# Layer 0 of a graph transformer: eight half slots of projections ahead of the first slot, later mix phases ten half slots forward

### Which function is being tuned?

```python
xn = _layernorm(x, axis=-1)
x = x + _L0_gnn_ref(xn, ...) + _L0_mix_ref(xn[None], ...)[0]

def _L0_gnn_ref(x, Wv, bv, wq, bq, wk, bk, src, dst):    # 3125 nodes, 50000 edges sorted by dst
    h = x @ Wv + bv
    q = h @ wq + bq
    k = h @ wk + bk
    e = q[src] + k[dst]
    c = jnp.where(e > 0, e, NEG_SLOPE * e)
    m = jax.ops.segment_max(c, dst, num_segments=n)
    ex = jnp.exp(c - m[dst])
    s = jax.ops.segment_sum(ex, dst, num_segments=n)
    attn = ex / s[dst]
    return jax.ops.segment_sum(h[src] * attn[:, None], dst, num_segments=n)

def _L0_mix_ref(x, Wqkv, ln1_g, ln1_b, W1, b1, W2, b2, ln2_g, ln2_b):
    q, k, v = jnp.split(jnp.einsum('nfc,oc->nfo', x, Wqkv), 3, axis=-1)     # then 8 heads of 32
    q = jax.nn.elu(q) + 1.0
    k = jax.nn.elu(k) + 1.0
    kv = jnp.einsum('nshd,nshm->nhmd', k, v)
    ksum = jnp.sum(k, axis=1)
    z = 1.0 / (jnp.einsum('nlhd,nhd->nlh', q, ksum) + EPS_ATTN)
    t = jnp.einsum('nlhd,nhmd,nlh->nlhm', q, kv, z).reshape(n, f, c)
    x1 = layer_norm(t + x, ln1_g, ln1_b)
    h = jax.nn.gelu(jnp.einsum('nfc,oc->nfo', x1, W1) + b1, approximate=False)
    y = jnp.einsum('nfc,oc->nfo', h, W2) + b2
    return layer_norm(y + x1, ln2_g, ln2_b)
```

### What was edited?

The 25 projections begin at half slot -8 instead of 2, so eight half slots of the mix run ahead of slot 0, with the key dots spread among them on VectorE, which now write to another buffer. Queries, MLP and final stage begin ten half slots earlier. The edge sums are cleared in slot 1 instead of at the start, and the zeros that open the sums on TensorE come from a small buffer. The loads of the row-end keys are issued after the first one-hot rows and the normalisation weights, and the comparison of them moves into slot 0.

```diff
--- before.py
+++ after.py
@@ -2105,7 +2105,8 @@
     ON_ACT0 = 4
     WEIGH, SUM = 5, 6
     SLOTS0 = GROUPS + SUM
-    PROJECT, QUERY, MLP, FINAL = 2, 31, 88, 146
+    EARLY = 8
+    PROJECT, QUERY, MLP, FINAL = -EARLY, 21, 78, 136
     with Phase(nc, "score_mix_sum") as ph:
         ph.for_gathers(*[f"gathered{h}" for h in range(LANES)])
         ps = S.ps
@@ -2174,11 +2175,6 @@
         @block.sync
         def _(sp):
             sp.dma_start(Wqkv[:, :, :], A["WqkvT"].rearrange("(c p) n -> p c n", p=P)).then_inc(ph["qkv_in"], 16)
-            for m, o in enumerate((0, P, 1, P + 1)):
-                sp.dma_start(row_keys[m // 2][:, m % 2, :], bass.AP(S.key_dram.tensor, o, [[STEPS * P, 1], [P, STEPS]]),
-                             allow_slow_non_contiguous=True
-                             ).then_inc(ph["row_keys_in"], 16)
-
             def chunk_keys(c):
                 if c >= 2:
                     sp.wait_ge(ph["cuts_made"], c - 1)
@@ -2196,6 +2192,11 @@
             for m, src in enumerate(("ln1_g", "ln1_b", "ln2_g", "ln2_b")):
                 sp.dma_start(rows[:, m, :], bcast(A[src])).then_inc(ph["rows_in"], 16)
             sp.dma_start(b2[:, :], bcast(A["mb2"])).then_inc(ph["rows_in"], 16)
+            for m, o in enumerate((0, P, 1, P + 1)):
+                sp.dma_start(row_keys[m // 2][:, m % 2, :], bass.AP(S.key_dram.tensor, o, [[STEPS * P, 1], [P, STEPS]]),
+                             allow_slow_non_contiguous=True
+                             ).then_inc(ph["row_keys_in"], 16)
+
             for g in range(3, GROUPS):
                 if g % CHUNK == 3:
                     chunk_keys(g // CHUNK)
@@ -2315,6 +2316,8 @@
                 a.activation(powers[0:STEPS_C, :], shifted[0:STEPS_C, :], ACT.Exp).then_inc(ph["exps"], 1)
 
             act.wait_ge(ph["ones_made"], 1)
+            for u in range(-EARLY, 0):
+                mix(u)
             for s in range(SLOTS0):
                 if s == WEIGH - 1:
                     act.wait_ge(ph["prepared"], 1)
@@ -2609,35 +2612,47 @@
                 moments(tile(u, MLP + 5, 2), S.ln2_mv)
                 final_b(tile(u, FINAL))
 
-            v.memset(S.acc[:, :, :], 0.0).then_inc(ph["zeros_made"], 1)
-            onehot(0)
-            onehot(1)
-            v.memset(vf[:, :, :, P:P + 1], 1.0).then_inc(ph["ones_made"], 1)
-            for t in range(NODE_TILES):
-                if t >= 2:
-                    dve.wait_ge(ph["k_dotted"], t - 1)
-                v.tensor_tensor_reduce(out=kf[:, t % 2, :], in0=S.QF[:, t, :], in1=S.uqk[:, 1, 0:D], scale=1.0,
+            def k_dot(t):
+                if t >= 3:
+                    dve.wait_ge(ph["k_dotted"], t - 2)
+                v.tensor_tensor_reduce(out=xr[:, t % 3, :], in0=S.QF[:, t, :], in1=S.uqk[:, 1, 0:D], scale=1.0,
                                        scalar=0.0, op0=ALU.mult, op1=ALU.add, accum_out=S.qk[:, 1, t:t + 1]
                                        ).then_inc(ph["k_dotted"], 1)
+
+            def row_cuts():
+                dve.wait_ge(ph["row_keys_in"], 64)
+                for n in range(2):
+                    own(v.tensor_tensor(row_cut[:, n, :], row_keys[n][:, 0, :], row_keys[n][:, 1, :], ALU.not_equal))
+                own.wait()
+                own(v.tensor_scalar(row_cut[:, :, :], row_cut[:, :, :], -BIG, None, ALU.mult))
+                own.wait()
+                dve.sem_inc(ph["prepared"], 1)
+
+            own(v.memset(kvs[:, :, :], 0.0))
+            own.wait()
+            dve.sem_inc(ph["zeros_made"], 1)
+            v.memset(vf[:, :, :, P:P + 1], 1.0).then_inc(ph["ones_made"], 1)
+            for u in range(-EARLY, 0):
+                for t in range((u + EARLY) * NODE_TILES // EARLY, (u + EARLY + 1) * NODE_TILES // EARLY):
+                    k_dot(t)
+                mix_a(u)
+                mix_b(u)
             dve.wait_ge(ph["k_dotted"], NODE_TILES)
             for m in range(2):
                 own(v.tensor_scalar(S.qk[:, 1, :], S.qk[:, 1, :], S.qk_bias[:, m:m + 1], None, ALU.add))
                 own.wait()
             split_three(v, own, k3, S.qk[:, 1, :])
             dve.sem_inc(ph["k_split"], 1)
+            onehot(0)
+            onehot(1)
             for x in (fwd, bwd, shifted):
                 own(v.memset(x[:, :], 0.0))
             own(v.memset(carry[:, :, :], -BIG))
             dve.wait_ge(ph["firsts_psum"], 1)
             own(v.tensor_scalar(first[:, 0, :], ps[:, 5, 0:CHUNKS], S.iota_col[:, 0:1], None, ALU.is_equal))
-            dve.wait_ge(ph["row_keys_in"], 64)
-            for n in range(2):
-                own(v.tensor_tensor(row_cut[:, n, :], row_keys[n][:, 0, :], row_keys[n][:, 1, :], ALU.not_equal))
             own.wait()
             own(v.tensor_scalar(first[:, 1, :], first[:, 0, :], -1.0, 1.0, ALU.mult, ALU.add))
-            own(v.tensor_scalar(row_cut[:, :, :], row_cut[:, :, :], -BIG, None, ALU.mult))
-            own.wait()
-            dve.sem_inc(ph["prepared"], 1)
+            own.wait()
             for s in range(SLOTS0):
                 onehot(s + 2)
                 if ends_chunk(s):
@@ -2656,6 +2671,11 @@
                 add(s - SUM, 3)
                 mix_b(2 * s + 1)
                 add(s - SUM, 4)
+                if s == 0:
+                    row_cuts()
+                if s == 1:
+                    own(v.memset(S.acc[:, :, :], 0.0))
+                    own.wait()
                 if s % CHUNK == 2 and s < GROUPS:
                     cuts(s // CHUNK)
                 if ends_chunk(s):
@@ -2684,6 +2704,8 @@
                 pe.wait_ge(ph["score_ready"], c + 1)
                 if c:
                     pe.wait_ge(ph["weights_ready"], c)
+                else:
+                    pe.wait_ge(ph["prepared"], 1)
                 tr(ps[0:STEPS_C, 5, 0:P], S.scoreX[:, cols(c)], S.ident[:, :]).then_inc(ph["score_psum"], 1)
 
             def weight_cols(c):
@@ -2843,12 +2865,14 @@
             mm(ps[:, 5, 0:CHUNKS], S.ones[0:1, :], S.relX[0:1, ::STEPS_C], start=True, stop=True
                ).then_inc(ph["firsts_psum"], 1)
             pe.wait_ge(ph["zeros_made"], 1)
-            mm(ps[:, 3, 0:2 * (P + 1)], S.acc[0:1, 0, 0:P], S.acc[0:1, 1:3, :].rearrange("p a n -> p (a n)")[:, 0:2 * (P + 1)],
+            mm(ps[:, 3, 0:2 * (P + 1)], kvs[0:1, 0, 0:P], kvs[0:1, :, :].rearrange("p a n -> p (a n)"),
                start=True, stop=False)
             pe.wait_ge(ph["qkv_in"], 16)
+            for u in range(-EARLY, 0):
+                mix_a(u)
+                mix_b(u)
             pe.wait_ge(ph["k_split"], 1)
             dst_keys(0)
-            pe.wait_ge(ph["prepared"], 1)
             for s in range(SLOTS0):
                 total(s - SUM, 0)
                 mix_a(2 * s)
```

### What does the profiler show before the change?

One profiled execution on the slowest core, in us unless ns is written; L12 is line 12 of the kernel. 1 busy time (PEld: TensorE's weight loads), 2 busy tenths in 40 slices (PEclk: granted clock), 3 DMA queues, 4 the chain that ended last, 5 costly groups with the idle time before them and its releaser, 6 DMA issues. The chain is left out here.

```text
span 2491.0 us, 41817 instructions
## 1 busy us (share of the span) xinstructions
PE 1864.7 (75%) x10078; PEld 1451.7 (58%) x10079; DVE 1408.3 (57%) x4713; ACT 959.1 (39%) x2590; POOL 1124.3 (45%) x1583
## 2 busy tenths in 40 slices
PE   3688887777873799999954745555666469978996
PEld 2356655555552799999922534333444357757873
DVE  6568886666666411111135478777776677773533
ACT  2465655555433133323301222121222169945440
POOL 1767776556300111111153347777777558830000
PEclk7898888887686699999955877567666579989995
DMA  5645444334204455555422347888888679940001
GB/s 141 160 109 139 124 128 104 103 105 109 62 1 134 161 185 182 177 189 173 167 76 70 108 156 239 221 229 224 230 235 234 169 217 281 283 127 1 1 1 52
DMA packets 248808, 361.80 MB, mean 145 GB/s; under 512 B 36630, under 2 KB 203568, under 8 KB 248684
## 3 DMA queue, kind: packets, MB, share of 16 engines
q1 hardware_dynamic: 139000, 173.01, 22.4%
q0 software_dynamic: 45408, 124.48, 19.8%
q10 hardware_dynamic: 64276, 62.81, 7.4%
HBM read 284.30 MB, written 75.90 MB: 145 GB/s over the span
## 5 line engine op out<-in xcount | busy, mean ns | idle before, releaser
L2222 POOL DMA_INDIRECT re_mix_sum_xn_of_sources<-h_table,src_by_step x420 | 403.0, 960 | 255.3 <-issue 112.6
L507 POOL DMA_INDIRECT score_mix_el_of_sources<-el_table,score_mix_gather_idx x420 | 411.2, 979 | 117.6 <-issue 115.6
L1706 PE MATMUL ps<-er_parts,score_mix_dst_onehot_T 128*128 x1260 | 272.8, 377 | 168.8 <-DVE score_mix_dots L1618 153.2
L2705 PE MATMUL ps<-re_mix_sum_xn_of_sources,_mix_sum_weighted_onehot 128*128 128x257 f32 x840 | 315.8, 478 | 50.6 <-DVE edge_sums L2447 46.5
L1706 PEld LDWEIGHTS ps<-er_parts,score_mix_dst_onehot_T 128*128 128x128 bf16 x1260 | 133.1, 122 | 228.7 <-issue 184.9
L1535 ACT ACTIVATE ps<-ps 128x1280 f32<-128x1280 f32 x84 | 102.6, 1222 | 417.5 <-DVE ps L1609 417.5
L2447 DVE TENSOR_TENSOR edge_sums<-edge_sums,ps 128x257 f32 x399 | 166.7, 418 | 167.0 <-PE ps L2705 140.5
L1163 ACT ACTIVATE experts_hidden_T<-ps,experts_g_b_b 128x128 f32<-128x128 f32 x448 | 127.6, 368 | 270.6 <-PE ps L1206 270.6
L2705 PEld LDWEIGHTS ps<-re_mix_sum_xn_of_sources,_mix_sum_weighted_onehot 128*128 128x128 f32 x840 | 159.5, 227 | 104.2 <-DVE edge_sums L2447 81.1
L1206 PEld LDWEIGHTS ps<-experts_xe_T,experts_expert_w 128*128 128x128 f32 x1792 | 210.8, 193 | 5.2 <-ACT experts_hidden_T L1163 1.2
L1206 PE MATMUL ps<-experts_xe_T,experts_expert_w 128*128 128x128 f32 x1792 | 211.4, 277 | 1.8 <-DVE experts_xe_T L1132 1.8
(11 more groups left out here) (466 smaller groups left out, 3416.6 us busy)
## 6 DMA issues: line engine op xcount, KB each, us to landing
experts_expert_w<-in_eW SPq DMA_DIRECT2D x56, 1024.0 KB, 5.0
rows_by_step<-score_mix_el_of_sources ACTq DMA_DIRECT2D x84, 640.0 KB, 4.4
aggregate_step_rows<-rows_by_step SPq DMA_DIRECT2D x84, 640.0 KB, 5.7
score_mix_sum_rel_bcast<-rel_by_step_rows SPq DMA_DIRECT2D x84, 160.0 KB, 3.2
score_mix_rel_bcast<-rel_by_step_rows SPq DMA_DIRECT2D x84, 160.0 KB, 4.5
expert_w<-in_eW SPq DMA_DIRECT2D x8, 1024.0 KB, 11.9
y_by_slot<-experts_y_rows ACTq DMA_DIRECT2D x56, 128.0 KB, 1.7
re_mix_sum_xn_of_sources<-h_table,src_by_step POOLq DMA_INDIRECT x420, 2.9
```

What stands on the lines that cost most here:

```text
L507: nc.gpsimd.indirect_dma_start(got[:, h, j, :], None, table, bass.IndirectOffsetOnAxis(ap=idx[:, h, j:j + 1], axis=0)).then_inc(ph[f"gathe ...
L1706: mm(z(half)[:, j * D:(j + 1) * D], hot_j, S.er3[:, bass.ds(b, 1), m, :].squeeze(1), start=m == 0, stop=m == 2)
L2222: nc.gpsimd.indirect_dma_start(got[:, g % LANES, j, :], None, S.htab_dram, bass.IndirectOffsetOnAxis(ap=S.srcX[:, g * GROUP + j:g * GROUP ...
L2705: mm(ps[:, 6 + m % 2, 0:D + 1], hotw[:, g % 2, j, :], got[:, g % LANES, j, :], start=True, stop=True).then_inc(ph["sums_psum"], 1)
```

### How long did it take before?

| | us |
|---|---|
| median of 3 runs | 2493.8 (2492.87 to 2498.52) |
| the profiled execution | 2492.72, span 2491.0 |
| PE / DVE / ACT / POOL busy | 1864.7 / 1408.3 / 959.1 / 1124.3 |
| gathers of the layer-0 stage, L2222 | 420, 960 ns of POOL each |
| its edge sums on PE, L2705 | 840 instructions, 315.8 busy |

### What did the forecast say?

The prediction saw no work removed, only overlap changed, with gathers the limit at 6.25 us a slot in places. First part about zero, end net -7 us: 2493.8 - 7 = 2487 us, range 2474 to 2496.

### Did it help?

New time over old: 1.0029, so close to no change.

The changed kernel takes 2502.25 us (median of 20 runs, 2488.66 to 2508.52) beside 2495.57 us of the kernel before on the same chips. The ratio is 1.0029, 95% interval 1.0018 to 1.0039: slower by 0.3%, and above the range of the prediction.

A forecast was written before the change was run, and what follows sets the result against it.

The forecast's parts named there:

- Slot 0 begins 5 to 8 us later: Stage start: seven early projections, from weights estimated at 63 us, take some 20 to 24 us, delaying slot 0 by 5 to 8 us.
- The clearing in slot 1 holds VectorE for 5.41 us: Slot 1: clearing the edge sums there holds up VectorE for 5.41 us, and the delay reaches the gathers.
- The first part comes out at about zero, -4 to +5 us: Start and projection slots together: later start, slots given back and warm tensor engine come to about zero, -4 to +5 us.
- a warm TensorE that finishes two more projections per slot in slots 0 to 5: Slots 0 to 5: the warm tensor engine finishes two projections more per slot; no separate size in us was given.
- Four slots with projections fewer give back 3.6 us: Projection slots: four loaded slots fewer, at 0.9 us each, give back 3.6 us.
- At the end three slots lose their mix, 12 us less: After the last gather: three slots lose their mix, 3.9 us each, 12 us less.
- The same work in slots that the gathers pace costs 5 us: End: the mix work moved into three slots paced by gathers costs 1 to 2.5 us each, +5 us.
- -7 was forecast: End of the stage: 12 us less after the last gather and 5 us more in gather-paced slots, net -7 us.
- The strongest way to the other side: Start: late weights and low clock delay slot 6's first sums and the gathers by over 12 us, giving 2500 us.

### Why was the prediction wrong?

The main cause, outright: the kernel became 0.29% slower because two parts of the change cost about 0.3% each, together twice what the early projections bring.

- Clearing the edge sums in slot 1, in the middle of the pipeline, costs 0.27 to 0.31%. With the clearing alone put back at the start, the ratio to the kernel before fell from 1.0029 to 1.0002; with the later phases already back, it fell from 1.0002 to 0.9971.
- Beginning queries, MLP and final stage ten half slots earlier costs 0.27 to 0.31% as well. With these phases alone back at their old places the ratio was 1.0002; with the clearing already at the start, putting them back again gave 0.9971. By medians instead of ratios the split is less even, 0.15 to 0.19% for the clearing and 0.29 to 0.33% for the phases, so which of the two is larger is not settled.
- With both undone, what is left of the change brings 0.29% (ratio 0.9971, 0.9952 to 0.9991): the eight half slots of projections ahead of slot 0, and with them the key dots spread among them, the other order of small loads, the later row-end comparison and the small buffer of zeros. No run had these small changes without the early projections. The trace shows where the gain is made: 3.5 us behind the kernel before at the scores of slot 3, the kernel is 3.9 us ahead at slot 19, and most of that is won in slots 11 to 19 (49.4 us against 54.5), where the kernel before still had projections up to slot 13.

Point by point:

- *Slot 0 begins 5 to 8 us later, since the weights arrive at about 63 us and TensorE is cold.* Too pessimistic. TensorE began on them at 58.49 us, and the destination keys of slot 0 came at 80.47 us instead of 79.10, 1.4 us later.
- *The clearing in slot 1 holds VectorE for 5.41 us.* The mechanism was named and its size missed. VectorE's 5.41 us stopped TensorE for 4.15 us, and the 1.2 GHz behind the gap took 2.4 us more (3.62 and 1.23 us against 1.88 and 0.61): 6.5 us of the tensor engine. A run agrees: from the first destination keys to the scores of slot 3 it took 22.1 us, and 15.7 us with the clearing at the start. With the edge sums cleared twice in slot 1, slot 3 came another 10.6 us later (1.7 us of it a later start of the stage) and the ratio to the kernel before rose from 1.0029 to 1.0045, some 4 us.
- *The first part comes out at about zero, -4 to +5 us.* This step failed. First sums came 11.8 us later, the gathers of the eleventh group stood 10.7 us, and slot 31 was 6.9 us late. The prediction's own terms, a start 5 to 8 us later and 5.41 us of clearing against 3.6 us given back, add to some 7 to 10 us of delay. What brought them to zero was a gain without a size, a warm TensorE that finishes two more projections per slot in slots 0 to 5. There is no such gain: by the code both kernels pass two projections a slot from slot 2 on, and ahead of it the changed kernel passes three more (six instead of three before the scores of slot 3), which cost time. The 11.8 us are 1.4 us of later start, 2.0 us net for these projections (15.7 us against 13.6 from the first destination keys to the scores of slot 3, with the clearing at the start), 6.5 us for the clearing, and 1.9 us between slot 3 and the first sum, where one projection met the low clock again (3.32 us against 1.98).
- *Four slots with projections fewer give back 3.6 us.* With the queries back they do: slots 11 to 19 then took 49.4 and 49.5 us in two kernels. With early queries they took 52.7 to 54.6 us in three, and 50.9 us in the fourth, where the edge sums were cleared twice. Over slots 11 to 31 the two sets are apart, 128.3 and 129.8 us against 132.1 to 134.0. The prediction counted the freed slots as light although the same change filled them with queries. That is the second failed step.
- *At the end three slots lose their mix, 12 us less.* Right in kind: from slot 83 to the next stage three traces with MLP and final stage forward took 33.7 us on average and five with them back 42.6, 8.9 us less.
- *The same work in slots that the gathers pace costs 5 us.* Nearly right in size, 6.7 us (slots 71 to 83: 103.4 against 96.7 us), but it isn't all: slots 31 to 71 took 304.6 against 303.2, 1.4 us more. Together -0.8 us, where -7 was forecast: the third failed step. The slots of the final stage are not paced by gathers: 12 of them took 103.4 us, 8.6 us each, against the 6.25 us of five gathers. Moving them under the gathers buys next to nothing.
- *The strongest way to the other side, first sums over 12 us late and 2500 us.* The numbers are near to what happened, 11.8 us and 2502.25 us, but that is luck: the delay came by the clearing and full slots and not by late weights, and the place of the later phases cost as much again. All outcomes slower by over 0.2% had been given a chance of 0.13.

What stays open is why the phases cost 0.3%, some 7 us, when timed, while the traces show 4 us of it in slots 11 to 31 and no clear rest behind slot 31. Single traces cannot show the rest: the code behind this stage, the same in all kernels, takes from 1761.5 to 1769.5 us in them. With the queries alone forward the ratio was 1.0015 (1.0001 to 1.0030), so the share of the queries is open too.

### What carries over to other kernels?

When work moves into an idle stretch, look at what the same edit puts where that work has left, and at the light slots behind it: they are where a late pipeline catches up, and filling them at once keeps some 4 us of the delay here. Give every gain in such a sum a size of its own; the one that was left without a size was the one that did not exist. A clearing or another block on one engine belongs where its readers are idle anyway; in the middle of a pipeline it costs much of its own length (4.15 of 5.41 us here), and the low clock behind the gap (2.4 us), on the engine that waits. Take such an edit apart before judging it: here the part that helped by 0.3% was hidden under two of 0.3% that hurt.

### What did the runs show of the hardware?

Not expected: with clearing at the start, between GpSimd's first gather and the key dots, that first gather takes 7.91 us in all three kernels built so with early projections, against 1.32 us in the changed kernel and 1.18 us in the kernel before, which also cleared at its start. The clearing lay inside it, 57.84 to 63.25 us. It begins 1.17 us after the gather does, and the gather ends 1.33 us after it, so each of the two pieces outside the clearing is as long as a whole first gather elsewhere. In the kernel before the clearing ran from 55.94 to 61.35 us, beside the first five gathers, and these took 0.94 to 1.18 us. Why the gather was held up in one case and not in the other isn't settled. The rows of the kernel with clearing first, GpSimd's first gather and the clearing on VectorE:

```profile
56.67 7.91 POOL L2223 DMA_INDIRECT re_mix_sum_xn_of_sources<-h_table,src_by_step  x1 [52.87 <-POOLq L94]
```

```profile
57.84 5.41 DVE L2635 MEMSET edge_sums<- 128x6425 f32 x1 [1.31 <-issue]
```

All later gathers of the first ten groups come some 7 us later: the twentieth starts 32.1 us after the first, against 25.0 us in the changed kernel. The ten lanes do not hide it. The eleventh group starts at 126.3 to 128.1 us in these three kernels, against 119.39 us in the kernel before, and it is late by GpSimd's own pace, without a wait for the sums. In the kernel with the clearing first and the phases back the delay is made up by the hundredth gather (191.1 us against 191.6).
